# A relational graph layer on one core: the direct stage sums rows of x in fp32 by a weighted selection matrix

## The chip, the cores and the metric

The kernel runs on one core of a Trainium2 chip. The metric is the device time in microseconds of one execution; the median of several runs is given.

## The reference

There are 12,500 nodes with 64 features, 200,000 edges sorted by target node `dst`, 64 relations. Each edge carries a weight, and the message of an edge is the source's row times the weight, transformed by the matrix of the edge's relation.

```python
W = jnp.einsum('rb,bio->rio', comp, basis)
msg = node_feats[src] * norm
seg = etype.astype(jnp.int32) * N + dst
s = jax.ops.segment_sum(msg, seg, num_segments=R * N).reshape(R, N, -1)
h = relu(jnp.einsum('rni,rio->no', s, W) + bias)
res = relu(node_feats @ res_w.T + res_b)
y = h + res                       # batch norm over the nodes, then
x = _layernorm(x + (y - mean) * rsqrt(var + BN_EPS) * gamma + beta)
```

## The kernel before

An edge tile is 128 edges, one per partition. There are 1563 of them, and they are treated in two ways.

**The table.** For each node and each relation, TensorE computes the transformed row (`x @ W[r]`) from bf16 parts, ScalarE and VectorE evacuate it, and SyncE writes it to a table in HBM (some 200 MB). While that goes on, GpSimd gathers raw rows of x for the first 520 tiles (the direct tiles), in rings of eight tiles, by `indirect_dma_start` (L379), and stores them to `x_direct` in HBM (L388).

**The main loop**, 65 turns (`TURNS`). Each turn treats 16 tiles by the table (four groups of four tiles; q = 0 to 3) and 8 tiles directly (four pairs of two tiles, one pair beside each group).

- *Groups.* GpSimd gathers the 16 tiles' rows from the table (L435), one indirect DMA for each tile, into 16 slots. TensorE multiplies each gathered tile by a selection matrix of 128 target columns that holds the edge weight (`sum_group`, L514) and accumulates four tiles in a PSUM bank. VectorE makes the selection matrices one group ahead (`selection`, L870: is_equal with the key, then times the weight), waits for `window_summed`, copies the indices of the group four further on into the freed slots (`indices`, L858), and adds the sum into `hT` (`add_window`, L885). GpSimd waits for `index_ready` ahead of each group's four gathers.
- *Pairs.* SyncE loads the pair's rows of x (L337). VectorE multiplies them by the weights (`prepare_pair`, L892) and makes a 0/1 selection matrix in bf16 of 512 columns for each of the two tiles (`select_pair`, L900). A column is a key, target node minus base (8 nodes) times 64 plus relation. Since the rows are fp32, they are split into three bf16 parts: ScalarE casts the high part (L684), VectorE subtracts (`remainder`, L907), ScalarE casts the middle part (L686), VectorE subtracts again and writes the low part (`finish_pair`, L912). TensorE sums tile by tile, for three parts and for the even and the odd relations (`sum_pair`, L538: 12 matmuls of 64 weights columns by 256 columns, even relations into partitions 0 to 63, odd ones into 64 to 127). ScalarE evacuates a pair's bank into `pair_sums` (`evacuate_pair`, L695), in the loop one pair behind.
- *Transform.* In the first half of the next turn, TensorE multiplies the turn's `pair_sums` by the relation matrices (`transform`, L552, 16 relation pairs after group 0 and 16 after group 1), and VectorE adds the eight results into `hT` (`add_direct`, L923) between its other work in groups 2 and 3. One chunk of the residual product per turn (L560, L670) fills in.

VectorE's order in a group is written out by hand: `prepare_pair`, `add(0)`, `select_pair` 0, `add(1)`, `select_pair` 1, `add(2)`, `remainder`, `selection` (four instructions), `add(3)`, `finish_pair`, then the wait for `window_summed`, `indices`, `add_window`. TensorE's is `sum_group`, `transform` for q below 2, `sum_pair`. SyncE may overwrite a pair's rows of x when `pair_scaled` says that VectorE has read them.

**The end.** Relu, residual sum, batch statistics and the layer norm follow after the last sum.

Of the kernel before, what the change touches and what calls it, by code (L numbers as in the profile page):

```python
# [33 lines left out]
P = 128  # L34
N_NODES = 12500
N_EDGES = 200000
F = 64
RELS = 64
# [9 lines left out]
BANK = 512  # L48
# [5 lines left out]
QUADS = 4  # L54
# [4 lines left out]
PAIR = 2  # L59
# [39 lines left out]
def gnn_program(nc, x_rows, x2T, src_cols, type_cols, dst_cols, dst_flat, weight_cols, basis2, compT,  # L99
# [5 lines left out]
    with ctx:  # L105
# [35 lines left out]
        pair_select = y_stage[:, 3072:4096].bitcast(bf16).rearrange("p (s j c) -> p s j c", s=2, j=PAIR)  # L141
        direct_x = y_stage[:, 4096:4608].rearrange("p (q c) -> p q c", q=QUADS)
        scaled = y_stage[:, 4608:4864].rearrange("p (s c) -> p s c", s=2)
        scaled_rem = y_stage[:, 4864:5120].rearrange("p (s c) -> p s c", s=2)
        parts = y_stage[:, 5120:5504].bitcast(bf16).rearrange("p (t s c) -> p t s c", t=3, s=2)

# [75 lines left out]
        pair_scaled = sem("pair_scaled")  # L222
        pair_selected = sem("pair_selected")
        pair_high = sem("pair_high")
        pair_rem = sem("pair_rem")
        pair_mid = sem("pair_mid")
        pair_low = sem("pair_low")
# [80 lines left out]
        def _(sp):  # L308
# [23 lines left out]
            with sp.If((group_span < WINDOW) & (direct_span < NARROW)):  # L332
                def load_direct(i):
                    for q in range(QUADS):

                        wait(sp, pair_scaled, QUADS * (i - 1) + q + 1)
                        sp.dma_start(direct_x[:, q, :], x_direct[i, :, q * PAIR * F:(q + 1) * PAIR * F]  # L337
                                     ).then_inc(direct_loaded[q], 16)
# [13 lines left out]
        def _(pool):  # L352
            nc.gpsimd.iota(node_iota[:, :], [[1, WIDE]], base=0, channel_multiplier=0,
                           allow_small_or_imprecise_dtypes=True).then_inc(constants, 1)
            nc.gpsimd.iota(key_iota[:, :], [[1, 2], [RELS, NARROW], [2, REL_PAIRS]], base=0, channel_multiplier=0,
# [123 lines left out]
        def _(pe):  # L479
# [48 lines left out]
            def sum_pair(n, q):  # L528

                pe.wait_ge(pair_selected, n + 1)  # L530
                pe.wait_ge(pair_low, n + 1)
# [3 lines left out]
                for j in range(PAIR):  # L535
                    for part in range(3):
                        for parity in range(2):
                            last = nc.tensor.matmul(  # L538
                                psum[parity * F:(parity + 1) * F, bank + j * half:bank + (j + 1) * half],
                                parts[:, part, q % 2, j * F:(j + 1) * F],  # L540
                                pair_select[:, q % 2, j, parity * half:(parity + 1) * half],
                                start=(part == 0), stop=(part == 2))
# [24 lines left out]
            with pe.If((group_span < WINDOW) & (direct_span < NARROW)):  # L567
                def both(i):
                    for q in range(QUADS):
# [4 lines left out]
                        sum_pair(n, q)  # L574
# [47 lines left out]
        def _(act):  # L622
# [56 lines left out]
            with act.If((group_span < WINDOW) & (direct_span < NARROW)):  # L679
                def split_pair(n, q):  # L680
                    act.wait_ge(pair_scaled, n + 1)

                    wait(act, pairs_summed, n - 1)
                    nc.scalar.copy(parts[:, 0, q % 2, :], scaled[:, q % 2, :]).then_inc(pair_high, 1)  # L684
                    act.wait_ge(pair_rem, n + 1)
                    nc.scalar.copy(parts[:, 1, q % 2, :], scaled_rem[:, q % 2, :]).then_inc(pair_mid, 1)  # L686

                def evacuate_pair(n, i, q):
                    act.wait_ge(pairs_summed, n + 1)
                    if q == 0:  # L690
# [5 lines left out]
                        pair_sums[:, :, q * columns:(q + 1) * columns].rearrange("p r (j n) -> p j n r", j=PAIR),  # L696
                        psum[:, bank:bank + BANK].rearrange("p (j n r) -> p j n r", j=PAIR, n=NARROW),
                    ).then_inc(pairs_evacuated, 1)

                def pairs(i):  # L700

                    for q in range(QUADS):
                        n = QUADS * i + q
                        split_pair(n, q)
                        if q > 0:
                            evacuate_pair(n - 1, i, q - 1)
                        elif not (isinstance(i, int) and i == 0):
                            evacuate_pair(n - 1, i - 1, QUADS - 1)
# [5 lines left out]
                evacuate_pair(TURNS * QUADS - 1, TURNS - 1, QUADS - 1)  # L714
# [28 lines left out]
        def _(dve):  # L743
# [144 lines left out]
            def prepare_pair(n, i, q):  # L888

                t = n * PAIR  # L890
                dve.wait_ge(direct_loaded[q], 16 * (i + 1))
                nc.vector.tensor_tensor(scaled[:, q % 2, :].rearrange("p (j f) -> p j f", j=PAIR),  # L892
                                        direct_x[:, q, :].rearrange("p (j f) -> p j f", j=PAIR),
                                        weight[:, bass.ds(t, PAIR)].unsqueeze(2).broadcast_to([P, PAIR, F]),
                                        ALU.mult).then_inc(pair_scaled, 1)

                wait(dve, pairs_summed, n - 1)

            def select_pair(n, q, j):
                last = nc.vector.tensor_scalar(pair_select[:, q % 2, j, :], key_iota[:, :],  # L900
                                               direct_key[:, bass.ds(n * PAIR + j, 1)], None, ALU.is_equal)
                if j == PAIR - 1:
                    last.then_inc(pair_selected, 1)

            def remainder(n, q):
                dve.wait_ge(pair_high, n + 1)
                nc.vector.tensor_tensor(scaled_rem[:, q % 2, :], scaled[:, q % 2, :], parts[:, 0, q % 2, :],  # L907
                                        ALU.subtract).then_inc(pair_rem, 1)

            def finish_pair(n, q):  # L910
                dve.wait_ge(pair_mid, n + 1)
                nc.vector.tensor_tensor(parts[:, 2, q % 2, :], scaled_rem[:, q % 2, :], parts[:, 1, q % 2, :],  # L912
# [257 lines left out]
```

## Time and profile before

| what | value |
|---|---|
| time, median of 3 runs | 2234.38 us (2232.74 to 2237.02) |
| span of the profiled execution, first to last instruction | 2228.7 us |
| what lies around the span (median less span) | 5.7 us |
| first gather from the table, start | 784.6 us |
| last gather from the table, start | 2128.5 us |
| gathers from the table | 1043 |

The profile is of one execution, whose own time is known only as its span of 2228.7 us; the median of the runs is 5.7 us above it. Busy time counts only compute and weight loads; for GpSimd it counts the work of an indirect DMA's issue. "Idle before" is the engine's idle time just ahead of an instruction, with what ended it.

### The profile page before, as it was taken

Reading aid. Unit: us, or ns where it says so; the run is one execution under the profiler, and the core shown is the slowest. Engines: PE = TensorE matmul, PEld = TensorE weight load, DVE = VectorE, ACT = ScalarE, POOL = GpSimd, SP = SyncE. Lnnn points to the kernel's source line nnn. Section 1 sums busy time; section 2 is a strip of 40 time slices with the busy share of each in tenths; the row PEclk is TensorE's granted clock in tenths of the full one; section 3 lists DMA queues with packets and bytes.
Section 4 is the critical chain, followed back from the end, with each engine's and each line's share of the span. In section 5 each row is a group of like instructions: output and inputs, shape, how many; then the busy total and the mean of one; then the engine's idle time right before and its main releaser. Section 6 shows DMA issues by size and latency. Waiting matters only on the chain.

```text
span 2228.7 us, 43990 instructions
## 1 busy us (share of the span) xinstructions
PE 1536.1 (69%) x12063; PEld 1026.8 (46%) x12112; DVE 1296.2 (58%) x4200; ACT 661.2 (30%) x1105; POOL 1627.7 (73%) x1740
## 2 busy tenths in 40 slices
PE   4989999899920057766677666676676667667738
PEld 2434333333300046655555555555555555555628
DVE  6756566766610056666666666666666666666664
ACT  4333333333310023233333323333323333333232
POOL 6767777777777777777777777777777777777751
PEclk8999999999965567898988999989999998898769
DMA  9999999999951111111111111111111111111101
GB/s 339 363 391 395 397 396 395 375 397 397 396 202 47 51 43 39 38 39 37 38 38 37 39 39 38 38 39 39 38 38 39 38 38 38 38 37 38 36 7 58
DMA packets 153186, 307.94 MB, mean 138 GB/s; under 512 B 37675, under 2 KB 71154, under 8 KB 152835
## 3 DMA queue, kind: packets, MB, share of 16 engines
q1 hardware_dynamic: 96849, 238.62, 28.0%
q0 software_dynamic: 55616, 68.82, 11.6%
q10 hardware_dynamic: 704, 0.32, 0.0%
q8 instruction: 6, 0.10, 0.0%
q14 instruction: 11, 0.09, 0.0%
HBM read 81.84 MB, written 225.77 MB: 138 GB/s over the span
## 4 chain that ended last, share of the span: by engine, by line
POOL 48%; issue 23%; DMA 14%; PE 9%; DVE 4%; POOLq 1%; DVEq 1%; ACT 0%; ACTq 0%
POOL gathered_rows L435 26%; POOL h_arena L379 20%; DMA gathered_rows<-message_table,index_slot 13%; PE psum L514 4%; PE psum L552 2%; PE psum L616 2%; POOL x_direct L388 2%; DVE index_slot L858 2%; POOL direct_index L373 1%; DVE y_stage L1064 1%; PE psum L538 0%; DMA x_direct<-h_arena 0%; DMA direct_src<-src_cols 0%; DVE y_stage L870 0%; DVEq L858 0%
## 5 line engine op out<-in xcount | busy, mean ns | idle before, releaser
L435 POOL DMA_INDIRECT gathered_rows<-message_table,index_slot x1043 | 1027.2, 985 | 318.7 <-issue 279.4
L514 PE MATMUL psum<-y_stage,gathered_rows 128*64 128x128 f32 x2086 | 439.3, 313 | 568.3 <-DMA gathered_rows<-message_table,index_slot 537.9
L379 POOL DMA_INDIRECT h_arena<-x_rows,direct_index x520 | 500.1, 962 | 192.9 <-issue 139.0
L514 PEld LDWEIGHTS psum<-y_stage,gathered_rows 128*64 128x64 f32 x2086 | 236.6, 148 | 748.8 <-DMA gathered_rows<-message_table,index_slot 555.2
L870 DVE TENSOR_SCALAR y_stage<-node_iota,dst_key,weight 128x128 f32<-128x128 f32 x1044 | 297.4, 354 | 139.8 <-POOL h_arena L429 139.8
L695 ACT COPY y_stage<-psum 128x512 f32<-128x512 f32 x260 | 267.4, 1029 | 309.7 <-PE psum L552 309.7
L829 DVE COPY y_stage<-psum 128x1024 f32<-128x1024 f32 x196 | 239.7, 1225 | 183.8 <-DMA message_table<-y_stage 128.4
L552 PEld LDWEIGHTS psum<-y_stage,w_pairs 128*64 128x64 f32 x4160 | 331.3, 168 | 0.4 <-ACT y_stage L695 0.3
L552 PE MATMUL psum<-y_stage,w_pairs 128*64 128x64 f32 x4160 | 330.9, 252 | 0.0
L500 PE MATMUL psum<-w_mid,x_hm 128*128 128x512 bf16 x784 | 301.1, 384 | 29.1 <-DVE x_hl L811 24.6
L656 ACT COPY y_stage<-psum 128x1024 f32<-128x1024 f32 x196 | 198.3, 1012 | 394.5 <-DMA message_table<-y_stage 270.2
L499 PE MATMUL psum<-w_lowhigh,x_hl 128*128 128x512 bf16 x735 | 282.4, 384 | 41.1 <-DVE y_stage L829 19.4
L501 PE MATMUL psum<-w_high,x_hm 128*128 128x512 bf16 x784 | 301.0, 384 | 0.0
L538 PE MATMUL psum<-y_stage 128*64 128x256 bf16 x3120 | 279.9, 293 | 1.1 <-issue 0.5
L858 DVE COPY index_slot<-row_index 128x4 int32 (+1 forms) x264 | 60.9, 232 | 359.1 <-PE psum L514 346.3
L900 DVE TENSOR_SCALAR y_stage<-key_iota,direct_key 128x512 bf16<-128x512 f32 x520 | 249.6, 503 | 0.0
L538 PEld LDWEIGHTS psum<-y_stage 128*64 128x64 bf16 x3120 | 204.1, 117 | 8.3 <-issue 6.6
L684 ACT CAST y_stage<-y_stage 128x128 bf16<-128x128 f32 x260 | 78.3, 301 | 392.6 <-DVE y_stage L892 392.6
L499 PEld LDWEIGHTS psum<-w_lowhigh,x_hl 128*128 128x128 bf16 x784 | 76.8, 98 | 225.3 <-issue 119.9
L686 ACT CAST y_stage<-y_stage 128x128 bf16<-128x128 f32 x260 | 77.4, 298 | 175.5 <-DVE y_stage L907 175.5
L923 DVE TENSOR_TENSOR h_arena<-h_arena,psum 64x8 f32 x520 | 79.7, 153 | 84.6 <-PE psum L552 83.7
L501 PEld LDWEIGHTS psum<-w_high,x_hm 128*128 128x128 bf16 x784 | 77.3, 99 | 95.4 <-issue 4.9
(101 smaller groups left out, 955.8 us busy)
## 6 DMA issues: line engine op xcount, KB each, us to landing
message_table<-y_stage SPq DMA_DIRECT2D x392, 512.0 KB, 10.6
gathered_rows<-message_table,index_slot POOLq DMA_INDIRECT x1043, 2.4
x_direct<-h_arena POOLq DMA_DIRECT2D x65, 256.0 KB, 7.1
y_stage<-x_direct SPq DMA_DIRECT2D x260, 64.0 KB
h_arena<-x_rows,direct_index POOLq DMA_INDIRECT x520, 6.5
xT<-x2T SPq DMA_DIRECT2D x1, 6144.0 KB, 29.6
out<-y_stage SPq DMA_DIRECT2D x12, 256.0 KB, 2.0
h_arena<-basis SPq DMA_DIRECT2D x1, 2048.0 KB, 8.2
```

The source lines that it names most:

```text
L379: pool.indirect_dma_start(out=direct_rows[:, s, k, :], out_offset=None, in_=x_rows, in_offset=bass.IndirectOffsetOnAxis(ap=direct_index[:, ...
L435: pool.indirect_dma_start(out=gathered_rows[0:rows, slot, :], out_offset=None, in_=table, in_offset=bass.IndirectOffsetOnAxis(ap=index_slo ...
L499: nc.tensor.matmul(psum[:, at], x_hl[:, t, :], w_lowhigh[:, at], start=True, stop=False)
L500: nc.tensor.matmul(psum[:, at], x_hm[:, t, :], w_mid[:, at], start=False, stop=False)
L501: last = nc.tensor.matmul(psum[:, at], x_hm[:, t, :], w_high[:, at], start=False, stop=True)
L514: last = nc.tensor.matmul(psum[0:F, q * BANK:q * BANK + width], gathered_rows[0:rows, slot, :], rhs(k, rows), start=(k == 0), stop=(k == t ...
L538: last = nc.tensor.matmul(psum[parity * F:(parity + 1) * F, bank + j * half:bank + (j + 1) * half], parts[:, part, q % 2, j * F:(j + 1) * ...
L552: last = nc.tensor.matmul(psum[0:F, 6 * BANK:6 * BANK + DIRECT_PER_TURN * NARROW], w_pairs[:, r, :], pair_sums[:, r, :], start=(r == 0), s ...
L695: nc.scalar.copy(pair_sums[:, :, q * columns:(q + 1) * columns].rearrange("p r (j n) -> p j n r", j=PAIR), psum[:, bank:bank + BANK].rearr ...
L829: nc.vector.tensor_copy(stage(t, u), unit_psum(u)).then_inc(dve_free, 1)
L870: last = nc.vector.tensor_scalar(select[:, s, k, :], node_iota[:, 0:WINDOW], dst_key[:, bass.ds(t, 1)], weight[:, bass.ds(t, 1)], ALU.is_e ...
L900: last = nc.vector.tensor_scalar(pair_select[:, q % 2, j, :], key_iota[:, :], direct_key[:, bass.ds(n * PAIR + j, 1)], None, ALU.is_equal)
```

## The change

The direct rows are no longer scaled and split. TensorE takes the rows of x in fp32 as weights, and the selection matrix, in fp32, holds the edge weight where the key matches, as that of the groups does. `prepare_pair`, `remainder` and `finish_pair` on VectorE and both casts on ScalarE go, with their semaphores. SyncE's reload waits for `pairs_summed` instead of `pair_scaled`. Within a half (even or odd relations) the keys are laid out relation by relation with the eight nodes innermost, where they were node by node with 32 relations innermost; so the evacuation reads and writes runs of eight. ScalarE evacuates the pair in its own step rather than one behind.

```diff
-        pair_select = y_stage[:, 3072:4096].bitcast(bf16).rearrange("p (s j c) -> p s j c", s=2, j=PAIR)
+        pair_select = y_stage[:, 4608:6656].rearrange("p (s j c) -> p s j c", s=2, j=PAIR)
...
-                        wait(sp, pair_scaled, QUADS * (i - 1) + q + 1)
+                        wait(sp, pairs_summed, QUADS * (i - 1) + q + 1)
...
-            nc.gpsimd.iota(key_iota[:, :], [[1, 2], [RELS, NARROW], [2, REL_PAIRS]], base=0, channel_multiplier=0,
+            nc.gpsimd.iota(key_iota[:, :], [[1, 2], [2, REL_PAIRS], [RELS, NARROW]], base=0, channel_multiplier=0,
...
-            def sum_pair(n, q):
+            def sum_pair(n, i, q):
                 pe.wait_ge(pair_selected, n + 1)
-                pe.wait_ge(pair_low, n + 1)
+                pe.wait_ge(direct_loaded[q], 16 * (i + 1))
                 wait(pe, pairs_evacuated, n - 1)
                 for j in range(PAIR):
-                    for part in range(3):
-                        for parity in range(2):
-                            last = nc.tensor.matmul(
-                                psum[parity * F:(parity + 1) * F, bank + j * half:bank + (j + 1) * half],
-                                parts[:, part, q % 2, j * F:(j + 1) * F],
-                                pair_select[:, q % 2, j, parity * half:(parity + 1) * half],
-                                start=(part == 0), stop=(part == 2))
+                    for parity in range(2):
+                        last = nc.tensor.matmul(
+                            psum[parity * F:(parity + 1) * F, bank + j * half:bank + (j + 1) * half],
+                            direct_x[:, q, j * F:(j + 1) * F],
+                            pair_select[:, q % 2, j, parity * half:(parity + 1) * half],
+                            start=True, stop=True)
...
-                def split_pair(n, q):
-                    act.wait_ge(pair_scaled, n + 1)
-                    wait(act, pairs_summed, n - 1)
-                    nc.scalar.copy(parts[:, 0, q % 2, :], scaled[:, q % 2, :]).then_inc(pair_high, 1)
-                    act.wait_ge(pair_rem, n + 1)
-                    nc.scalar.copy(parts[:, 1, q % 2, :], scaled_rem[:, q % 2, :]).then_inc(pair_mid, 1)
...
-                        pair_sums[:, :, q * columns:(q + 1) * columns].rearrange("p r (j n) -> p j n r", j=PAIR),
-                        psum[:, bank:bank + BANK].rearrange("p (j n r) -> p j n r", j=PAIR, n=NARROW),
+                        pair_sums[:, :, q * columns:(q + 1) * columns].rearrange("p r (j n) -> p r j n", j=PAIR),
+                        psum[:, bank:bank + BANK].rearrange("p (j r n) -> p r j n", j=PAIR, n=NARROW),
...
             def select_pair(n, q, j):
+                t = n * PAIR + j
+                if j == 0:
+                    wait(dve, pairs_summed, n - 1)
                 last = nc.vector.tensor_scalar(pair_select[:, q % 2, j, :], key_iota[:, :],
-                                               direct_key[:, bass.ds(n * PAIR + j, 1)], None, ALU.is_equal)
+                                               direct_key[:, bass.ds(t, 1)], weight[:, bass.ds(t, 1)],
+                                               ALU.is_equal, ALU.mult)
...
-                        prepare_pair(n, i, q)
...
-                        remainder(n, q)
...
-                        finish_pair(n, q)
```

## Rows read from the trace of the kernel before

**Rows 1.** The page: busy time of each engine, and the chain that ended last.

```profile
PE 1536.1 (69%) x12063; PEld 1026.8 (46%) x12112; DVE 1296.2 (58%) x4200; ACT 661.2 (30%) x1105; POOL 1627.7 (73%) x1740
...
POOL 48%; issue 23%; DMA 14%; PE 9%; DVE 4%; POOLq 1%; DVEq 1%; ACT 0%; ACTq 0%
POOL gathered_rows L435 26%; POOL h_arena L379 20%; DMA gathered_rows<-message_table,index_slot 13%; PE psum L514 4%; PE psum L552 2%; PE psum L616 2%; POOL x_direct L388 2%; DVE index_slot L858 2%; POOL direct_index L373 1%; DVE y_stage L1064 1%; PE psum L538 0%; DMA x_direct<-h_arena 0%; DMA direct_src<-src_cols 0%; DVE y_stage L870 0%; DVEq L858 0%
```

**Rows 2.** Busy time by stage: stretch, length, engines, granted clock, DMA share, GB/s.

```profile
785.00:1000.00 215.00, 150.73 (x1404) 119.71 (x1405) 130.94 (x521) 64.57 (x131) 164.71 (x166) 0.80 0.16 39
...
1400.00:1600.00 200.00, 135.25 (x1396) 107.58 (x1395) 127.14 (x516) 63.80 (x130) 152.46 (x157) 0.91 0.16 39
```

**Rows 3.** Line L435 alone: durations in ns, then what ended its engine's idle time.

```profile
L435 POOL DMA_INDIRECT gathered_rows<-message_table,index_slot x1043: 912/945/1987, 784.6 to 2128.5; - x174
...
  issue: 279.4, 914
  DVE index_slot L858: 39.3, 129
```

**Rows 4.** The page's costliest groups: count, busy us, mean ns, idle before, releaser.

```profile
L435 POOL DMA_INDIRECT gathered_rows<-message_table,index_slot x1043 | 1027.2, 985 | 318.7 <-issue 279.4
L514 PE MATMUL psum<-y_stage,gathered_rows 128*64 128x128 f32 x2086 | 439.3, 313 | 568.3 <-DMA gathered_rows<-message_table,index_slot 537.9
...
L870 DVE TENSOR_SCALAR y_stage<-node_iota,dst_key,weight 128x128 f32<-128x128 f32 x1044 | 297.4, 354 | 139.8 <-POOL h_arena L429 139.8
L695 ACT COPY y_stage<-psum 128x512 f32<-128x512 f32 x260 | 267.4, 1029 | 309.7 <-PE psum L552 309.7
L829 DVE COPY y_stage<-psum 128x1024 f32<-128x1024 f32 x196 | 239.7, 1225 | 183.8 <-DMA message_table<-y_stage 128.4
...
L858 DVE COPY index_slot<-row_index 128x4 int32 (+1 forms) x264 | 60.9, 232 | 359.1 <-PE psum L514 346.3
L900 DVE TENSOR_SCALAR y_stage<-key_iota,direct_key 128x512 bf16<-128x512 f32 x520 | 249.6, 503 | 0.0
```

**Rows 5.** Groups by line and shape, from 1000 to 2100 us, same columns.

```profile
L912 DVE TENSOR_TENSOR y_stage<-y_stage 128x128 bf16<-128x128 f32 x213 | 61.1, 287 | 22.2 <-issue 12.6 <-DVE h_arena L923 8.7
L892 DVE TENSOR_TENSOR y_stage<-y_stage,weight 128x128 f32<-128x128 f32 x214 | 60.0, 280 | 19.7 <-issue 19.7
...
L907 DVE TENSOR_TENSOR y_stage<-y_stage 128x128 f32<-128x128 f32 x214 | 59.9, 280 | 10.2 <-ACT y_stage L684 10.2
```

**Rows 6.** Timeline of TensorE, start and duration in us, in three places.

```profile
1402.56 0.85 PE L538 MATMUL psum<-y_stage 128*64 128x256 bf16 x11
...
1412.78 3.13 PE L552 MATMUL psum<-y_stage,w_pairs 128*64 128x64 f32 x30
...
1417.78 1.91 PE L552 MATMUL psum<-y_stage,w_pairs 128*64 128x64 f32 x30
...
2127.37 1.65 PE L538 MATMUL psum<-y_stage 128*64 128x256 bf16 x11
```

**Rows 7.** Timeline of GpSimd and VectorE, 1416 to 1425 us.

```profile
1416.31 0.94 POOL L435 DMA_INDIRECT gathered_rows<-message_table,index_slot  x1 [0.30 <-issue]
...
1420.06 0.94 POOL L435 DMA_INDIRECT gathered_rows<-message_table,index_slot  x1 [0.30 <-issue]
1420.13 0.49 DVE L900 TENSOR_SCALAR y_stage<-key_iota,direct_key 128x512 bf16<-128x512 f32 x1
...
1420.61 0.64 DVE L900 TENSOR_SCALAR y_stage<-key_iota,direct_key 128x512 bf16<-128x512 f32 x1
...
1421.30 1.03 POOL L435 DMA_INDIRECT gathered_rows<-message_table,index_slot  x1 [0.30 <-issue]
1421.44 1.10 DVE L870 TENSOR_SCALAR y_stage<-node_iota,dst_key,weight 128x128 f32<-128x128 f32 x4
...
1423.94 1.08 POOL L435 DMA_INDIRECT gathered_rows<-message_table,index_slot  x1 [0.30 <-issue]
1423.95 0.48 DVE L900 TENSOR_SCALAR y_stage<-key_iota,direct_key 128x512 bf16<-128x512 f32 x1
...
1424.42 0.47 DVE L900 TENSOR_SCALAR y_stage<-key_iota,direct_key 128x512 bf16<-128x512 f32 x1
```

More of the change, by code:

```diff
@@ L140, in gnn_program @@
         select = y_stage[:, 2048:3072].rearrange("p (s k n) -> p s k n", s=2, k=GROUP)
-        pair_select = y_stage[:, 3072:4096].bitcast(bf16).rearrange("p (s j c) -> p s j c", s=2, j=PAIR)
+        pair_select = y_stage[:, 4608:6656].rearrange("p (s j c) -> p s j c", s=2, j=PAIR)
         direct_x = y_stage[:, 4096:4608].rearrange("p (q c) -> p q c", q=QUADS)
-        scaled = y_stage[:, 4608:4864].rearrange("p (s c) -> p s c", s=2)
-        scaled_rem = y_stage[:, 4864:5120].rearrange("p (s c) -> p s c", s=2)
-        parts = y_stage[:, 5120:5504].bitcast(bf16).rearrange("p (t s c) -> p t s c", t=3, s=2)
         z_buf = y_stage[:, 0:6 * BANK].rearrange("p (s n) -> p s n", s=ZS)
@@ L221, in gnn_program @@
         direct_loaded = [sem(f"direct_loaded_{q}") for q in range(QUADS)]
-        pair_scaled = sem("pair_scaled")
         pair_selected = sem("pair_selected")
[L224 to L227, printed above, removed]
         pairs_summed = sem("pairs_summed")
@@ L573, in both @@
                             transform(i - 1, q)
-                        sum_pair(n, q)
+                        sum_pair(n, i, q)
                 both(0)
@@ L702, in pairs @@
                     for q in range(QUADS):
[L703 to L708, printed above, removed]
+                        evacuate_pair(QUADS * i + q, i, q)
                 pairs(0)
@@ L713, in _ @@
                     evacuate_res(i)
-                evacuate_pair(TURNS * QUADS - 1, TURNS - 1, QUADS - 1)
             with act.Else():
@@ L886, in add_window @@
                                         ALU.add).then_inc(sum_free, 1)
[L888 to L897, printed above, removed]
             def select_pair(n, q, j):
+                t = n * PAIR + j
+                if j == 0:
+                    wait(dve, pairs_summed, n - 1)
                 last = nc.vector.tensor_scalar(pair_select[:, q % 2, j, :], key_iota[:, :],
-                                               direct_key[:, bass.ds(n * PAIR + j, 1)], None, ALU.is_equal)
+                                               direct_key[:, bass.ds(t, 1)], weight[:, bass.ds(t, 1)],
+                                               ALU.is_equal, ALU.mult)
                 if j == PAIR - 1:
                     last.then_inc(pair_selected, 1)
[L905 to L912, printed above, removed]
-                                        ALU.subtract).then_inc(pair_low, 1)
             def add_direct(i, j, base):
```

## The prediction

> **What bounds the kernel now.** I read the page's busy times and its chain first. No engine is near its full span, but the chain that ended last goes 48% through GpSimd and 23% through "issue", and its two largest pieces are the gathers of L435 and L379 [rows 1]. TensorE's 69% of busy time is thus not yet a bound. The view of line L435 settles it for the main loop. The gathers start at 784.6 us and the last at 2128.5 us, so 1043 of them fill 1344 us. GpSimd's idle time before them is put down to "issue" 914 times, 279.4 us, and to the index copy L858 129 times, 39.3 us: 0.306 and 0.305 us each, the same [rows 3]. It never waits for anything longer than its own step from one gather to the next. So the index copies come early enough always (they run three groups ahead by the code), and the loop's length is 1043 x (0.985 + 0.306) = 1346 us, against 1344 measured [rows 3, 4]. Nothing of TensorE, VectorE or ScalarE is on that path. The reader is to see in the stage table that TensorE and VectorE are busy 68% and 64% of a stretch in mid-loop and 70% and 61% in the first [rows 2], and that TensorE waits 537.9 us for gathers in L514 [rows 4], 8.3 us in each of 65 turns of 20.7 us.
>
> What is not constant is the gather itself. Its median is 945 ns, its mean 985 [rows 3, 4]: 40 ns x 1043 = 42 us of the time is stretch. The timeline shows when. A gather with no VectorE instruction beside it takes 0.94 us. One takes 1.08 when a 512-column selection (L900) starts 0.48 us into it; one takes 1.03 beside a run of four L870. And where L900 starts 0.55 into a gather, the gather keeps its 0.94 and the selection takes 0.64 in place of 0.48 [rows 7]. So the two engines exclude each other on something: whoever has it first stretches the other. GpSimd appears to want it from about 0.6 us on, until its end.
>
> **The change, part by part.** All times here are against the profiled span of 2228.7 us; the median of the runs is 5.7 us above it, and I add that at the end.
>
> *Removed on VectorE:* L892, L907, L912, 280, 280 and 287 ns, 260 times each [rows 5]: 0.85 x 260 = 220 us of busy time, 3.4 us in a turn. *Removed on ScalarE:* two casts in each of 260 pairs. Neither engine is on the path, so both cost and return nothing directly. They are hidden by the gathers; without that cover the VectorE part would be worth up to 3.4 us a turn.
>
> *Changed on VectorE:* the selection gains a second scalar and an fp32 output. The trace has no such instruction. From below it costs what L900 costs, 503 ns; from above, L870's 354 ns for 128 columns plus 384 columns at the full 1.05 ns that the copy of 1024 columns shows against L892 ((1225 - 280)/896), 758 ns [rows 4, 5]. L870 has both scalars and fp32 output, and four of them take only 1.10 us together [rows 7], while L900 does 512 columns in less than 512 x 1.05 = 538 ns. So I take half the full rate: 354 + 384 x 0.52 = 555 ns, 50 more than L900. That is 520 x 0.05 = 26 us more busy time, against 220 removed.
>
> *TensorE:* 12 bf16 matmuls of 256 columns become 4 in fp32, which appear as two records each (as L514 has 2086 records for 1043 tiles [rows 4]). Now 11 records take 0.85 us at the high level of the clock (2.4 GHz) and 1.65 at the low one (1.2 GHz) [rows 6]. The fp32 price is read from L552: 30 records of 64 columns in 1.91 and 3.13 us, so 0.064 and 0.104 us each [rows 6]. At 256 columns that is about 0.23 us (0.42 at the low level, at most), 8 records: 1.8 us (3.3) if one follows another. If the halves for partitions 0 to 63 and 64 to 127 overlap as the bf16 ones do (11 in 0.85, 0.077 each), it is between half of that, 0.9, and 1.8. Between 0 and 1 us more in each pair, so 0 to 4 us in a turn, against 8.3 us of waiting for gathers. I take 2 us. It is hidden by that waiting. At the low level alone it would be 4 x (3.3 - 0.85) = 9.8 us, more than the cover by 1.5 us a turn, but the granted clock is 0.80 and 0.91 in the two stretches [rows 2], so most time is at the high one, and a busier engine gives no reason to expect less.
>
> *Evacuation:* L695 takes 1029 ns for 512 columns [rows 4]; with runs of eight it may fall toward 600 or stay. ScalarE waits 309.7 us for TensorE ahead of it [rows 4]: worth nothing. *Waits moved:* SyncE's reload waits for the sum of a pair instead of its scaling. Behind it only SyncE's next loads wait; TensorE needs them a turn of 20.7 us later. Before `select_pair` VectorE waits for the sum two pairs back, as it did. `sum_pair` no longer waits for ScalarE and VectorE in turn. What VectorE has queued behind its wait for `window_summed` is the index copy, and GpSimd has three groups, some 15 us, in hand. All hidden. The weight order and the iota change nothing in number.
>
> *What reaches the path* is therefore only how often VectorE's instructions catch a gather at the wrong moment. With the three removed, VectorE's order in a group becomes `indices`, `add_window`, selection, selection, four L870. The first 512-column selection moves 0.2 to 0.3 us earlier, the four L870 about 0.4 to 0.5 earlier. VectorE's group begins when the last gather has landed and been summed, so its place in the gather's cycle of 1.25 us is fixed, and these shifts move known overlaps. Where L900's second instruction now starts 0.48 into a gather and stretches it by 0.14 (group 3 [rows 7]), it would start near 0.25 to 0.3 and, being 50 ns longer, stretch by about 0.02 to 0.06. In group 2 the selections stand behind the wait for the transform, and stay where they are, near 0.55, where the gather wins. Its L870 come 0.2 earlier, for the one at 1421.30 a gain of some 0.05 to 0.09. Looking at the four groups of a turn so, I get 200 ns of stretch from selections in place of 280, 70 from L870 in place of 195, and leave what I can't assign (some 150) as it is. That is 0.2 us less in a turn, 65 x 0.2 = 13 us. The end of the kernel, 100 us after the last gather, stays; its last transform could gain 2 us at a higher clock. The two shares are my reading of many such pairs of rows; their bounds are that all stretch goes (-42 us), and that all of the 50 ns added to 520 selections lands on gathers and nothing is saved (+26 us).
>
> The Trainium skill ("SBUF — State Buffer", the section on SBUF's two separate sides) says that VectorE, in a two-port mode, and GpSimd take a shared port pair by an exclusive lock for the whole instruction, and the loser fully blocks. By that rule the longer fp32 selection holds the lock longer, which speaks against this change, and its sum would be the +26 us bound. The trace agrees only in part: a selection that runs in the first half of a gather of 0.94 us leaves it unstretched (L900 at 1420.13, for 0.49 [rows 7]).
>
> **The rivals.** *(a) No change.* The overlaps are only reshuffled: the total stretch stays near 42 us. For it: the trace has phases of all kinds and the group's start wanders by 0.3 us. Time 2234 us, within 0.2%, about 4.5 us, which is about what a measurement of this kernel can tell. *(b) The selection becomes the bound on the gathers: slower.* Place: the second 512-column selection of a group, where it begins before GpSimd asks. It stretches the gather by its own end plus 0.12 us less 0.94 (1424.42 + 0.47 + 0.12 - 1423.94 = 1.07 [rows 7]); at 555 ns and a start just before 0.55 that would be 0.2 to 0.25 us. It decides when such a start falls in more than two of the four groups: 65 x 0.5 = 33 us against the 18 us that selections cost now, so +15, time about 2250. Against it: by the shifts above, two groups leave that place and two sit just past it. *(c) TensorE becomes the bound:* if the fp32 halves don't overlap and the low clock lasts. 1.5 us x 65 = 98 us if throughout; at a quarter of the time, +25, time 2259. Against: 8.3 us of waiting a turn. *(d) The stretch nearly vanishes*, as it also came from two-input L907 and L912: -35 us, time 2199. *(e) VectorE's saved time shortens the loop directly*, 3.4 us x 65 = 221 us, 2013: spoken against by the idle times of [rows 3], 1 in 100.
>
> **How the numbers follow.** Forecast (a gain of 5 to 25 us, likeliest 14 with the end's share): 0.43. (d) 0.13, (a) 0.22, (b) 0.14, (c) 0.07, (e) 0.01. Faster by over 0.2% is the forecast, (d) and (e): 0.57; within it (a): 0.22; slower (b) and (c): 0.21. Time: 2228.7 - 14 + 5.7 = 2220 us. The likeliest case alone reaches from 2209 to 2229. The range takes in most of (d), all of (a) and (b): 2196 to 2250.
>
> **What would show it.** In the trace after: L435's idle time still 0.305 us each; its median 945 and its mean between 960 and 978; the new L900 at 530 to 580 ns; TensorE's pair at 0.9 to 1.8 us; L514 still waiting for gathers; first gather near 785. A gather's idle time above 0.31 with a releaser other than issue would prove (c) or a late index; a mean over 990, (b). I am wrong if the phases of VectorE against the gathers are not those that I moved, or if something I could not assign sets the stretch.

## The result

The changed kernel takes 2201.19 us (median of 4 runs, 2199.31 to 2201.64) against 2234.26 (median of 4, 2232.74 to 2237.02): ratio 0.9849, 95% interval 0.9836 to 0.9863. It is 33 us, or 1.5%, faster. The direction was forecast and the time lies in the range, but the gain is more than twice the 14 us that were forecast; the rival with nearly no stretch left (2199 us) was the closest.

The page of the kernel after, its busy times and the groups that answer to [rows 1] and [rows 4]:

```profile
PE 1578.9 (72%) x11023; PEld 1035.0 (47%) x11072; DVE 1162.1 (53%) x3420; ACT 421.1 (19%) x585; POOL 1602.0 (73%) x1740
...
L426 POOL DMA_INDIRECT gathered_rows<-message_table,index_slot x1043 | 1001.9, 961 | 318.7 <-issue 250.2
L505 PE MATMUL psum<-y_stage,gathered_rows 128*64 128x128 f32 x2086 | 425.2, 312 | 501.0 <-DMA gathered_rows<-message_table,index_slot 495.4
...
L677 ACT COPY y_stage<-psum 128x512 f32<-128x512 f32 x260 | 152.4, 586 | 1292.5 <-PE psum L528 680.7
L846 DVE TENSOR_SCALAR y_stage<-node_iota,dst_key,weight 128x128 f32<-128x128 f32 x1044 | 290.0, 348 | 140.6 <-POOL h_arena L420 140.6
L528 PE MATMUL psum<-y_stage 128*64 128x256 f32 x2080 | 357.4, 436 | 0.0
...
L868 DVE TENSOR_SCALAR y_stage<-key_iota,direct_key,weight 128x512 f32<-128x512 f32 x520 | 279.2, 560 | 17.4 <-issue 11.2
```

And line L426 alone (durations in ns: least, median, most; first and last start; then what ended the idle time), for [rows 3]:

```profile
L426 POOL DMA_INDIRECT gathered_rows<-message_table,index_slot x1043: 914/944/1651, 784.5 to 2102.9; - x174
...
  issue: 250.2, 818
  DVE index_slot L834: 68.6, 225
```

Read the idle column first: 318.7 us before and after, 0.305 us ahead of every gather. GpSimd still waits for nothing. Then the mean: 985 ns [rows 4] became 961, with the median at 945 and 944. VectorE lost 134 us of busy time and ScalarE 240, and neither is on the path. The loop is shorter by what the gathers lost of their stretch (their time over the unhindered 0.944 us): 1027.2 - 1001.9 = 25.3 us. The last gather starts 25.6 us earlier, the first one 0.1.

The span fell by 28.7 us (2228.7 to 2200.0); the end after the last gather, from 100.2 to 97.1, holds the other 3.1. Some 0.7 us of that is a shorter way to VectorE's last sum, as the last transform's 64 records take 4.59 us instead of 5.84. The rest is a stop of VectorE's queue behind the last sums. The first two rows are of the kernel before, the next two of the kernel after: ScalarE's first relu starts 3.3 us after VectorE's last sum (2137.49 + 2.16), then 0.75 us after it (2111.59 + 1.87). What makes the stop is not shown, and it is not tied to the change: three kernels below that are built on the kernel after have it as well, at 3.05 to 3.07 us (both with three instructions put back, and the last one).

```profile
2137.49 2.16 DVE L923 TENSOR_TENSOR h_arena<-h_arena,psum 64x8 f32 x8 [5.18 <-PE psum L552]
2142.97 1.33 ACT L721 ACTIVATE h_arena<-h_arena,cols 64x512 f32<-64x512 f32 x2 [11.84 <-DVEq L1043]
```

```profile
2111.59 1.87 DVE L882 TENSOR_TENSOR h_arena<-h_arena,psum 64x8 f32 x7 [0.50 <-DVE h_arena L882]
2114.21 11.13 ACT L697 ACTIVATE h_arena<-h_arena,cols 64x512 f32<-64x512 f32 x18 [8.90 <-DVEq L999]
```

The remaining 4.4 us of the 33 come from which executions were profiled. Time less span is 1.6 to 1.8 us, in the runs after and in those of the kernel before beside the experiments. So the profiled execution of the kernel before took about 2230.3 us, 4 us under its median; its runs beside the experiments spread from 2228.3 to 2239.3. No trace shows where a run of it at the median loses those 4 us. A hint is the kernel before with the new key order alone (below): the same median, but a profiled execution at 2236.37 us, and in it a mean gather of 992 ns in place of 985.

### The profile page after: what moved, and what is told of

The parts are those of the page before. It is cut to its first block, busy times and chain, and to the rows that moved or that the text cites. A ratio compares the mean times of both kernels' runs of the same rounds, so it can differ in the third digit from the quotient of the medians.

```text
span 2200.0 us, 40032 instructions
## 1 busy us (share of the span) xinstructions
PE 1578.9 (72%) x11023; PEld 1035.0 (47%) x11072; DVE 1162.1 (53%) x3420; ACT 421.1 (19%) x585; POOL 1602.0 (73%) x1740
## 4 chain that ended last, share of the span: by engine, by line
POOL 38%; DMA 23%; issue 19%; PE 14%; DVE 4%; POOLq 1%; DVEq 1%; ACT 0%; ACTq 0%
DMA gathered_rows<-message_table,index_slot 22%; POOL h_arena L370 20%; POOL gathered_rows L426 15%; PE psum L505 5%; PE psum L542 5%; DVE index_slot L834 2%; PE psum L528 2%; PE psum L606 2%; POOL x_direct L379 2%; POOL direct_index L364 1%; DVE y_stage L1020 1%; DVEq L834 1%; DMA direct_src<-src_cols 0%; DMA x_direct<-h_arena 0%; DVE xT L1006 0%
## 5 line engine op out<-in xcount | busy, mean ns | idle before, releaser
L426 POOL DMA_INDIRECT gathered_rows<-message_table,index_slot x1043 | 1001.9, 961 | 318.7 <-issue 250.2
L505 PE MATMUL psum<-y_stage,gathered_rows 128*64 128x128 f32 x2086 | 425.2, 312 | 501.0 <-DMA gathered_rows<-message_table,index_slot 495.4
L677 ACT COPY y_stage<-psum 128x512 f32<-128x512 f32 x260 | 152.4, 586 | 1292.5 <-PE psum L528 680.7
L528 PE MATMUL psum<-y_stage 128*64 128x256 f32 x2080 | 357.4, 436 | 0.0
L542 PE MATMUL psum<-y_stage,w_pairs 128*64 128x64 f32 x4160 | 314.8, 245 | 0.0
L542 PEld LDWEIGHTS psum<-y_stage,w_pairs 128*64 128x64 f32 x4160 | 312.9, 160 | 0.3 <-issue 0.3
L868 DVE TENSOR_SCALAR y_stage<-key_iota,direct_key,weight 128x512 f32<-128x512 f32 x520 | 279.2, 560 | 17.4 <-issue 11.2
L528 PEld LDWEIGHTS psum<-y_stage 128*64 128x64 f32 x2080 | 209.7, 154 | 10.8
L491 PEld LDWEIGHTS psum<-w_mid,x_hm 128*128 128x128 bf16 x784 | 77.2, 98 | 68.4 <-issue 3.6
L861 DVE TENSOR_TENSOR h_arena<-h_arena,psum 64x128 f32 x261 | 73.0, 280 | 12.5 <-PE psum L505 3.6
## 6 DMA issues: line engine op xcount, KB each, us to landing
message_table<-y_stage SPq DMA_DIRECT2D x392, 512.0 KB, 10.6
```

Source lines behind the costliest of these rows:

```text
L426: pool.indirect_dma_start(out=gathered_rows[0:rows, slot, :], out_offset=None, in_=table, in_offset=bass.IndirectOffsetOnAxis(ap=index_slo ...
L491: nc.tensor.matmul(psum[:, at], x_hm[:, t, :], w_mid[:, at], start=False, stop=False)
L505: last = nc.tensor.matmul(psum[0:F, q * BANK:q * BANK + width], gathered_rows[0:rows, slot, :], rhs(k, rows), start=(k == 0), stop=(k == t ...
L528: last = nc.tensor.matmul(psum[parity * F:(parity + 1) * F, bank + j * half:bank + (j + 1) * half], direct_x[:, q, j * F:(j + 1) * F], pai ...
L542: last = nc.tensor.matmul(psum[0:F, 6 * BANK:6 * BANK + DIRECT_PER_TURN * NARROW], w_pairs[:, r, :], pair_sums[:, r, :], start=(r == 0), s ...
```

## The experiments

**Which property of the removed instructions mattered.** Theory A: their place and length, which shifted the selections against the gathers. Theory B: their two SBUF inputs, which stretch a gather by themselves. First I put three instructions back into the kernel after, at the old places, whose output nobody reads.

```diff
+            def dummy(n, k):
+                wait(dve, dummy_done, 3 * n + k - 2)
+                nc.vector.tensor_tensor(dummy_out[:, k, :], y_stage[:, 3072:3200], y_stage[:, 3200:3328],
+                                        ALU.subtract).then_inc(dummy_done, 1)
...
+                        dummy(n, 0)
...
                         add(0)
                         select_pair(n, q, 0)
                         add(1)
                         select_pair(n, q, 1)
                         add(2)
+                        dummy(n, 1)
                         selection(g + 1, (q + 1) % 2)
...
+                        dummy(n, 2)
...
                         dve.wait_ge(window_summed, n + 1)
```

> The kernel after, with three fp32 subtractions of 128 columns, two inputs in SBUF, added on VectorE in each group at the places of the three instructions that the change removed; nobody reads their output. Theory A (the place of the selections against the gathers decides): the selections move back by 0.3 to 0.6 us, the mean gather rises from 961 ns to 975 to 995, time 2216 to 2236 us. Theory B (instructions with two SBUF inputs stretch gathers themselves): the same here, 975 to 995 ns. If neither, the mean stays at 961 and the time at 2201.

And the same with one input:

```diff
-                nc.vector.tensor_tensor(dummy_out[:, k, :], y_stage[:, 3072:3200], y_stage[:, 3200:3328],
-                                        ALU.subtract).then_inc(dummy_done, 1)
+                nc.vector.tensor_reduce(dummy_out[:, k, 0:1], y_stage[:, 3072:3200], AX.X,
+                                        ALU.max).then_inc(dummy_done, 1)
```

> The kernel after, with three reductions of 128 columns to one added on VectorE at the same three places: about as long as the subtractions, but with one input and in no doubled mode. Theory A: as in the run with two inputs, 975 to 995 ns, 2216 to 2236 us. Theory B: the mean gather stays within 5 ns of 961 and the time within 5 us of 2201.

The gathers on the two pages, two inputs and then one:

```profile
L427 POOL DMA_INDIRECT gathered_rows<-message_table,index_slot x1043 | 1055.3, 1012 | 318.7 <-issue 262.1
```

```profile
L427 POOL DMA_INDIRECT gathered_rows<-message_table,index_slot x1043 | 1018.9, 977 | 318.9 <-issue 250.0
```

2263.58 us (1.0127 of before, 1.0103 to 1.0152) and 2220.30 us (0.9927, 0.9908 to 0.9947). Against 2201 this is +62 and +19. The one-input run fell where theory A had it and refutes B alone; the two-input run is 27 us over what either said. Place and length cost 19 us here, and what else a subtraction has 43 more.

**Which selections make the stretch that is left.** Two kernels shorten one kind each to 2 columns.

```diff
+                c = KEYS if isinstance(n, int) and n < 2 else 2
-                last = nc.vector.tensor_scalar(pair_select[:, q % 2, j, :], key_iota[:, :],
+                last = nc.vector.tensor_scalar(pair_select[:, q % 2, j, 0:c], key_iota[:, 0:c],
```

> The kernel after, with the direct selections cut from 512 to 2 columns after the first two pairs (the direct sums are then left from those pairs, so the direct part of the sum is left out). All 520 instructions stay, some 0.27 us shorter. If the 512-column selections make most of the stretch that is left (16 ns a gather over 945), the mean gather falls to 948 to 953 and the time to 2187 to 2194; if the 128-column ones make it, the mean stays near 960 and the time near 2200.

```diff
+                c = WINDOW if isinstance(g, int) and g < FIRST_GROUP + 2 else 2
-                    last = nc.vector.tensor_scalar(select[:, s, k, :], node_iota[:, 0:WINDOW],
+                    last = nc.vector.tensor_scalar(select[:, s, k, 0:c], node_iota[:, 0:c],
```

> The kernel after, with the group selections cut from 128 to 2 columns after the first two groups (the rest of each selection matrix is stale, so the table part of the sum is left out). All instructions stay, each some 0.07 us shorter. If the 512-column selections make the stretch, the mean gather stays at 955 to 965 and the time near 2200; if the 128-column ones do, it falls under 952 and the time under 2192.

2192.65 us (0.9806, 0.9786 to 0.9827), mean gather 952 ns; and 2199.25 us (0.9836, 0.9816 to 0.9856), 957 ns. The 512-column selections make more of what is left: 9 us of some 17 by the time, against 2 us for the short ones.

**One part of the change alone**, in the kernel before:

```diff
-[[1, 2], [RELS, NARROW], [2, REL_PAIRS]]
+[[1, 2], [2, REL_PAIRS], [RELS, NARROW]]
...
-"p r (j n) -> p j n r"    and    "p (j n r) -> p j n r"
+"p r (j n) -> p r j n"    and    "p (j r n) -> p r j n"
```

> The kernel before with one part of the change alone: relation by relation key order and the evacuation that reads and writes runs of eight. The evacuation falls from 1029 to about 586 ns on ScalarE. Every theory in which the gathers on GpSimd set the time: within 5 us of before. Were ScalarE or the wait for pairs_evacuated of any weight: some us faster.

2232.53 us against 2234.04: 0.9997 (0.9987 to 1.0007), no change. The evacuation did fall, from 1029 ns [rows 4]:

```profile
L695 ACT COPY y_stage<-psum 128x512 f32<-128x512 f32 x260 | 151.0, 581 | 312.9 <-PE psum L552 312.9
```

**Each place by itself**: the kernel after with one subtraction per group.

> The kernel after with one subtraction of two SBUF inputs per group, at the place of the removed L892 (ahead of the selections). Theory B (such an instruction takes what a gather needs, where it falls on the gather's later part): at this place it starts 0.1 to 0.3 us into a gather or before it, so few gathers stretch: mean 961 to 972, time 2201 to 2213. Theory A (it is the shift of all that follows, 0.25 us): as much or more here than at the two later places, which shift less.

> The same with the one subtraction at the place of the removed L907, between the two 512-column selections and the four of 128 columns. Theory B: this is the place that stretches most, mean 970 to 990, 2211 to 2232 us. Theory A: less than at the first place, since only the four short selections behind it shift.

> The same with the one subtraction at the place of the removed L912, behind the four selections, where VectorE waits for TensorE next. Theory A: nothing behind it shifts, so within 4 us of 2201. Theory B: stretch wherever it meets a gather, mean 965 to 985, 2206 to 2226 us.

| place | time, us | ratio to before | mean gather, ns |
|---|---|---|---|
| ahead of the selections | 2251.04 | 1.0080 (1.0056 to 1.0105) | 1011 |
| ahead of the four short ones | 2218.99 | 0.9939 (0.9917 to 0.9960) | 977 |
| behind them | 2210.81 | 0.9890 (0.9862 to 0.9917) | 971 |

The two later places fell where theory B had them, and the last one, 10 us over 2201 with nothing behind it to shift, is outside theory A. The first place is 38 us over what theory B said; theory A had the order of the places right, with no number for it. Its cost sits in one spot: the seventh gather of each turn takes 1839 ns in the mean of the 65 turns, the fifteen others 956. The timeline there shows why (first run, second group of a turn):

```profile
1507.43 0.28 DVE L869 TENSOR_TENSOR y_stage<-y_stage 128x128 f32<-128x128 f32 x1
1507.61 1.93 POOL L427 DMA_INDIRECT gathered_rows<-message_table,index_slot  x1 [0.30 <-DVE index_slot L835]
1507.63 0.99 DVE L876 TENSOR_SCALAR y_stage<-key_iota,direct_key,weight 128x512 f32<-128x512 f32 x2
1508.55 1.10 DVE L847 TENSOR_SCALAR y_stage<-node_iota,dst_key,weight 128x128 f32<-128x128 f32 x4
```

Six selections run back to back, and the gather that began with them ends only at 1509.54. The ends point to the first two, of 512 columns, as what holds it: in 53 of the 65 turns this gather ends 0.91 to 0.93 us after the end of the second one (here 1508.62). Held by all six, it would end 0.82 us after the last, at 1510.47. In the groups where `add_direct` stands between selections, no such thing is seen. The other two places show another pattern. Below is the second place: a subtraction runs from 0.10 to 0.38 us into the gather.

```profile
1210.48 1.19 POOL L427 DMA_INDIRECT gathered_rows<-message_table,index_slot  x1 [0.30 <-issue]
1210.50 0.15 DVE L890 TENSOR_TENSOR h_arena<-h_arena,psum 64x8 f32 x1
...
1210.58 0.28 DVE L869 TENSOR_TENSOR y_stage<-y_stage 128x128 f32<-128x128 f32 x1
1210.78 1.10 DVE L847 TENSOR_SCALAR y_stage<-node_iota,dst_key,weight 128x128 f32<-128x128 f32 x4
```

In that kernel 134 of 231 stretched gathers (over 960 ns) end 0.81 to 0.83 us after the end of such a subtraction. Since an unhindered gather takes 0.944, this reads as a need for something about 0.12 us after its start, with the gather going on when the subtraction is over. The other stretched ones end 0.82 or 0.12 us after the end of a selection (72 and 56 of the 135 in the kernel after); the second kind reads as another need, 0.82 us after the start. This is theory C. Two runs test it against the subtractions at the first two places, with one input in place of two:

> The kernel after with one reduction of 128 columns (one input, no doubled mode) per group at the place of the removed L892; the same timing as the run with a subtraction there, which took 2251 us. Theory C, from the runs so far: a gather needs something at 0.12 us and again at 0.82 us; a two-input instruction that runs at 0.12 holds it until it ends, and so do selections that run at 0.12 or 0.82, back to back as a chain. At this place the cost comes from the chain of six selections of the second group being pushed onto a gather's start of need, not from the two inputs: 2240 to 2255 us, the seventh gather of a turn near 1.8 us in the mean. If it was the two inputs: 2200 to 2208.

> The same with the reduction at the place of the removed L907; the subtraction there took 2219 us, with 134 gathers that end 0.82 us after its end. Theory C: those 134 lose their stretch, 17 us in all, and the time is 2200 to 2208. Theory A (place alone): 2214 to 2222.

At the second place: 2207.09 us (0.9869, 0.9852 to 0.9885) in place of 2218.99. The same picture as above, 0.09 us into a gather, now with the gather at its 0.94 us and the four selections at the same distance behind:

```profile
1209.52 0.94 POOL L427 DMA_INDIRECT gathered_rows<-message_table,index_slot  x1 [0.30 <-issue]
1209.54 0.15 DVE L890 TENSOR_TENSOR h_arena<-h_arena,psum 64x8 f32 x1
1209.61 0.27 DVE L869 TENSOR_REDUCE y_stage<-y_stage 128x1 f32<-128x128 f32 x1
1209.81 1.10 DVE L847 TENSOR_SCALAR y_stage<-node_iota,dst_key,weight 128x128 f32<-128x128 f32 x4
```

This pair of runs shows that the kind of instruction matters, apart from place. A subtraction differs from a reduction in its second input, but also in writing 128 columns where the reduction writes one. The traces bear on that too. Counted are the gathers with an instruction running 0.12 us after their start, and those of them that take over 0.96 us and end 0.82 us after its end:

| instruction | kernel | running at 0.12 us | held to its end |
|---|---|---|---|
| subtraction, two inputs in SBUF | second place | 192 | 134 |
| L907, the same | before | 99 | 89 |
| L912, the same | before | 102 | 62 |
| reduction, one input | second place | 186 | 0 |
| `add_window` (L861), one input in SBUF and one in PSUM, writes 128 columns on 64 partitions | after | 52 | 0 |

Over all kernels, 2154 gathers had an instruction that reads PSUM running there, and none was held to its end. So it is the second input in SBUF, as far as these shapes can stand for the subtraction's. At the first place: 2238.04 us (1.0015, 1.0005 to 1.0026), still 37 us over the kernel after, the seventh gather at 1595 ns: a little under what theory C said, far over what the two inputs alone would leave. The expectation's chain of six is a chain of two again: in 34 turns that gather ends 0.91 to 0.93 us after the second 512-column selection.

**The register loads in the same group**, as another suspect for the seventh gather (1072 ns in the kernel after, over all 65 turns):

```diff
-                        if q == 1 and not first:
-                            direct_bases = load_bases(direct_base_row, (i - 1) * DIRECT_PER_TURN, DIRECT_PER_TURN)
                         add(3)
...
                         indices(g + QUADS, q)
+                        if q == 1 and not first:
+                            direct_bases = load_bases(direct_base_row, (i - 1) * DIRECT_PER_TURN, DIRECT_PER_TURN)
```

> The kernel after, with VectorE's load of the eight direct bases moved in the second group from between selections and wait to behind the index copy. The seventh gather of a turn has the most stretch, 115 ns in the mean. If this load has a part in it, the mean falls under 990 ns and the time by 3 to 7 us to 2194 to 2198; if only the selections do (theory C), it stays within 3 us of 2201.

2200.84 us (0.9841, 0.9822 to 0.9859); that gather's mean is 1056. The load has no part in it that could be told.

**The share of the two inputs in the kernel before.** The three instructions become reductions of the same 128 columns from the third pair on:

```diff
-                nc.vector.tensor_tensor(scaled_rem[:, q % 2, :], scaled[:, q % 2, :], parts[:, 0, q % 2, :],
-                                        ALU.subtract).then_inc(pair_rem, 1)
+                nc.vector.tensor_reduce(scaled_rem[:, q % 2, 0:1], scaled[:, q % 2, :], AX.X,
+                                        ALU.max).then_inc(pair_rem, 1)
```

> The kernel before, in which from the third pair on the three VectorE instructions with two SBUF inputs are reductions of the same 128 columns to one (one input, 268 ns in place of 280); all waits, casts and matmuls stay, and the direct part of the sum is left out. Theory C: the 153 gathers of the kernel before that end 0.82 us after the end of such an instruction lose their stretch, 11 us; with what shifts by 12 ns an instruction, 2218 to 2228 us against 2235 before. If the removed instructions mattered by their place alone: within 4 us of before.

```profile
L435 POOL DMA_INDIRECT gathered_rows<-message_table,index_slot x1043 | 1030.5, 988 | 318.7 <-issue 253.5
```

2228.64 us: 0.9979 (0.9966 to 0.9992), 4.7 us less by that ratio, just outside the 2218 to 2228 that were expected and under half of the 11 us. The profiled execution, its slowest, shows both sides. The stretched gathers fell from 373 to 176, and none ends 0.82 us after one of the reductions. The last eight of a turn fell from 267 ns of stretch together to 40 (15 us in 65 turns). But the seventh went from 1095 to 1349 ns (17 us): the selections of its group now lie where they hurt most. So the gain does not divide into two sums. Each edit moves the rest.

**A version that avoids both.** ScalarE, 19% busy in the kernel after, makes the direct selection as relu(w - w |key - column|), exact where keys are whole numbers and no weight is negative, and VectorE makes none:

```diff
+                def select_pair(n, q):
+                    wait(act, pairs_summed, n - 1)
+                    wait(act, pair_selected, n)
+                    for j in range(PAIR):
+                        t = n * PAIR + j
+                        nc.scalar.activation(distance[:, j, :], key_iota[:, :], ACT.Abs, scale=-1.0,
+                                             bias=direct_key[:, bass.ds(t, 1)]).then_inc(key_distance, 1)
+                    for j in range(PAIR):
+                        t = n * PAIR + j
+                        act.wait_ge(key_distance, t + 1)
+                        last = nc.scalar.activation(pair_select[:, q % 2, j, :], distance[:, j, :], ACT.Relu,
+                                                    scale=minus_weight[:, bass.ds(t, 1)],
+                                                    bias=weight[:, bass.ds(t, 1)])
+                    last.then_inc(pair_selected, 1)
```

> A candidate: the kernel after with the direct selection matrix made on ScalarE, relu(weight - weight*|key - column|), two passes of 512 columns for each tile, and no direct selection on VectorE. Theory C: the 15 us of stretch by selections lose the part of the 512-column ones; the mean gather falls from 961 to 947 to 953 ns, the time to 2185 to 2193 us, as with two columns (2192.6). Against it: ScalarE gets about 9.6 us more a turn of 20.2 and could come late for the sum of a pair; then TensorE's sum of the next group is late too, which the three groups in hand should cover.

```profile
L430 POOL DMA_INDIRECT gathered_rows<-message_table,index_slot x1043: 907/944/1062, 783.3 to 2086.2; - x174
```

```profile
L696 ACT ACTIVATE y_stage<-y_stage,weight 128x512 f32<-128x512 f32 x520 | 391.6, 802 | 0.0
...
L532 PE MATMUL psum<-y_stage 128*64 128x256 f32 x2080 | 324.2, 416 | 54.3 <-ACT y_stage L696 53.6
```

2186.41 us (0.9781, 0.9765 to 0.9798), 15 us under the kernel after, with the mean gather at 946 ns, a little under what was expected. No gather takes more than 1062 ns, and the stretch in all of them comes to about 2 us. TensorE now waits 54 us for ScalarE, which the groups in hand cover. It is the fastest version of the study.

## Why the prediction was right or wrong

**What bounds the loop** was right: 1043 gathers with 0.305 us ahead of each, before and after, and all else hidden. Rival (e), VectorE's time gained directly, had nothing to it: 134 us of VectorE's busy time went, and 25 us of the loop, all of it in the gathers.

**The prices off the path** held. The new selection takes 560 ns (555 said). A pair on TensorE takes 1.09 us for its 8 records at the high level, within 0.9 to 1.8 (four times L552's 0.064 is 0.26 and not 0.23, so the upper end should have been 2.0); by the busy times of its line (279.9 and 357.4 us) the sum takes 1.2 us more a turn, where 2 were taken, and the wait for gathers fell from 538 to 495 us only. VectorE lost 134 us of busy time, where the prediction's terms make 220 - 26 = 194: neighbours overlap (L907 at 1421.23 runs to 1421.51, L870 starts at 1421.44), so an instruction of 0.28 us gives back some 0.2. The timeline of the kernel after:

```profile
1408.65 1.09 PE L528 MATMUL psum<-y_stage 128*64 128x256 f32 x8
```

The evacuation fell to 586 ns and was worth nothing, as its own run shows.

**The step that failed** is "what reaches the path": 13 us from moved overlaps, where the gathers gave 25. Three things in it were wrong. First, the picture of one need, "from about 0.6 us on, until its end", did not cover what the subtractions do: they hold a gather from 0.12 us on. Second, the removed instructions were priced by their place alone, and "some 150" ns a turn of stretch was left as it is because I could assign it to nothing. Third, L870 was given stretch that was not its own. The gather of 1.03 us at 1421.30 [rows 7], put down to the four L870 beside it, ends at 1422.33, and that is 0.82 us after the end of this subtraction:

```profile
1421.23 0.28 DVE L907 TENSOR_TENSOR y_stage<-y_stage 128x128 f32<-128x128 f32 x1
```

The table sorts the stretched gathers (over 0.96 us) by the instruction whose end they follow by 0.12 or 0.82 us, and adds up their time over the median. Beside it stand the prediction's terms, ns a turn times 65.

| stretch by | forecast, before to after, us | measured, before to after, us |
|---|---|---|
| 512-column selections | 18 to 13 | 23.7 to 10.6 |
| 128-column selections | 13 to 5 | 4.8 to 4.7 |
| L907 and L912, two inputs in SBUF | in no term | 11.0 to 0 |
| not assigned | 10 to 10 | 3.0 to 1.7 |

The 11 us are 152 gathers; that they ended there because of the second input is what the runs with reductions show. The gain of the 512-column selections was forecast at 5 us and came to 13, that of the short ones at 8 and came to nothing. These are counts of coinciding ends; what each part would give alone stays open, since taking the second inputs from the kernel before gave 4.7 us. Why the 512-column selections lost more than half of their stretch is argued from place, and no run tests it by itself.

**The end** was taken to gain 2 us, and gained 3.1, mostly by the stop in VectorE's queue and not by the transform; since three kernels built on the changed one have that stop too, the size that fits was luck. **The 5.7 us around the span** were mis-sized: 1.6 belong there, and 4 were that one execution against its median.

**The rule on the port pair** was given too little weight. The Trainium skill ("SBUF — State Buffer", SBUF: two separate sides) has the lock also for a VectorE operation with two SBUF inputs against a GpSimd operation that reads SBUF, and says that the first one keeps it for the whole instruction. The trace agrees where VectorE holds: the 134 gathers at the second place end 0.814 to 0.828 us after the subtraction's end. It agrees less on the other side: four L847 ran from 0.29 us into a 0.94 us gather to past its end (1209.81, with the reduction at the second place), and neither was longer for it. The change removed instructions of just that kind, which the prediction named only in rival (d).

## What to carry to other kernels

When an engine is the bound and waits for nothing, look at the spread of its own instructions: the mean over the median, times the count, is what neighbours cost it. Find the neighbour by lining up ends, not by shares of busy time. Test a removed instruction by putting back one of the same length and another kind at the same place, and don't add up the parts: each edit moves the phase of what follows.

## What the runs showed of the hardware

An indirect DMA's issue on GpSimd (944 ns here) that meets a VectorE instruction with two SBUF inputs at about 0.12 us goes on when that instruction ends: 134 of 192 in one run. Reductions with one input, and instructions that read PSUM, never showed it.

Selections (one SBUF input, fp32 or bf16 output) held it in some phases only. Of the gathers with a selection running at 0.12 us, 34 of 263 (128 columns) and 38 of 141 (512) were held to its end in the kernel after. Later in the gather the selection's start decides. All 40 gathers into which a 512-column selection began at 0.30 to 0.40 us were stretched; of the 89 into which it began at 0.50 to 0.75 us none was, and there the selection took up to 0.69 us instead of 0.53. "A need at 0.82 us" is thus a name for where the gathers end, and not more.

A hold can last over the boundary between two selections. With three reductions put back, 31 gathers end 0.82 us after the last of two or three selections in a row (one of 1.61 us at 1144.60); the one shown above, over two, took 1.93 us.

Eight fp32 records of 256 columns into two halves of the partitions take 1.09 us at the high level, where eight in a row at L552's rate (1.91 us for 30 records of 64 columns) would take about 2.0. That fits neighbours on different halves that overlap.
